# A different order of products, norms and block moves in a cross-attention and feed-forward kernel

## Chip, cores and metric

One core of one Trainium2 chip runs the whole program. The metric is the time of the execution on the device in microseconds (us), as the median of several runs; one more execution was profiled.

## The reference

For 32 batches of x (512 x 512) and ctx (512 x 512), all float32:

```python
q = layernorm(x) @ Wq.T + bq;  k = ctx @ Wk.T + bk;  v = ctx @ Wv.T + bv
x = x + softmax(q @ k.T) @ v
x = x + layernorm(x) @ (W + up_aux @ (lora_up @ (lora_down @ down_aux))).T + b
```

Neither layernorm has a weight, the scores aren't scaled, and the softmax runs over the 512 rows of ctx.

## The kernel before

**Products.** Every float32 product is made of three in the fast format fp32r: an operand is split into `hi` (rounded) and `lo` (the rest), and hi x hi, hi x lo and lo x hi are summed. `product` does this for one output tile of 128 rows by 512 columns: four chunks of 128 (index c) times three matmuls (lines 876 to 878), 12 matmuls. A batch b has five stages of four such products (tiles j): `g` (G = M x normed x, where M holds Wq and Wk multiplied together once), `scores`, `v`, `ffn` and `output`. `ffn(b - 1)` is done in the step of batch b, ahead of `output(b)`. TensorE's order in a step is G 0 to 3, v(0), scores 0 to 3, v(1) to v(3), ffn 0 to 3 of the batch before, output 0 to 3. `g` and `v` share two PSUM banks (`bank_gv`), `ffn` and `output` two others (`bank_af`); `scores` has four (`bank_s`). A product writes a bank again once its `lo` has been made, so g(2) waits for `g_lo_set` of tile 0, g(3) for that of tile 1.

**Splits.** ScalarE makes `hi` (`hi_of_g`, `hi_of_v`, `hi_of_p`, `hi_of_x1`, `hi_of_xn`, `hi_of_ctx`), VectorE makes `lo` of g, v and p (`lo_of_g`, `lo_of_v`, `lo_of_p`; the last reads two operands in SBUF), POOL makes `lo` of ctx, xn and x1 (`lo_of_ctx`, `lo_of_xn`, `lo_of_x1`). The name `gT_lo` in the trace is g's lo part.

**Norms.** The first norm of batch b + 1 is made in step b: `stats_of_x` of four tiles on VectorE, `rstd_of_x` on POOL (one power and one product for all four tiles, so it waits for all four statistics), `norm_of_x` on ScalarE. `dot_of_x` on VectorE gives a per-row number that goes into the softmax's shift. Second norm, of batch b, follows `output(j)`: `x1_and_its_stats` on VectorE, `rstd_of_x1` on POOL, `norm_of_x1` on ScalarE.

**Transposes.** Normed x (xn), the probabilities (p) and the second normed x (x1) are turned in blocks of 32 x 32 by VectorE (`turn_xn`, `turn_p`, `turn_x1`) into `x_blocks` or `p_blocks`, and `move_blocks` on SyncE's queue puts the blocks in place with 16 DMAs of 64 KB for each. xn and x1 share `x_blocks`, p has `p_blocks`. The moves land on the semaphores `xnT_in`, `pT_in`, `x1T_in`.

**Order.** All order is written out by hand: each engine has a function `step(third, slot, first, last)` that lists its work for a batch, and a semaphore for each kind of result. An engine takes its list strictly in turn, so what stands behind a wait waits too. `every_batch` calls `step` for the first batch, then in a loop of ten rounds with three steps each (slots 1, 2, 0), then for the last. `output(0)` and `output(1)` wait for `y_of(b - 1, 2)` and `y_of(b - 1, 3)` on VectorE, which stand behind `lo_of_p`; `ffn(2)` and `ffn(3)` wait for `y_of(b - 1, 0)` and `y_of(b - 1, 1)`.

Of the kernel before, what the change touches and what calls it, by code (L numbers as in the profile page):

```python
# [12 lines left out]
Q = 32  # L13
# [4 lines left out]
def xattn_ffn_kernel(nc, x, ctxT, wq, wk, wkT, wvT, wT, bq, bk_column, bk, bv, b_ffn,  # L18
# [11 lines left out]
    with ExitStack() as stack:  # L30
# [29 lines left out]
        p_blocks = sb("p_blocks", [P, NQ, NT, NT, Q])  # L60
        x_blocks = sb("x_blocks", [P, NQ, NT, NT, Q])
# [11 lines left out]
        wkT_raw = p_blocks[:, :, :, :, :].rearrange("p d c j r -> p d (c j r)")  # L73
        spare = x_blocks[:, :, :, :, :].rearrange("p d c j r -> p d (c j r)")
# [156 lines left out]
        def _(sp):  # L231
# [46 lines left out]
            def step(third, slot, first=False, last=False):  # L278
# [10 lines left out]
                if not first:  # L289
                    sp.wait_ge(x1_turned, count(b - 1, NT - 1))  # L290
                    move_blocks(x_blocks, x1T_lo, x1T_in)
                if not last:
                    sp.wait_ge(ctx_lo_set, count(b, NT - 1))
                    load_ctx(b + 1)
                if not first:
                    sp.wait_ge(p_turned, count(b - 1, NT - 1))
                    move_blocks(p_blocks, pT_lo, pT_in)
                if not last:
                    sp.wait_ge(g_done, count(b, NT - 1))
                    sp.wait_ge(xn_turned, count(b, NT - 1))  # L300
                    move_blocks(x_blocks, xnT_lo, xnT_in)
# [12 lines left out]
        def _(act):  # L314
# [3 lines left out]
            def norm_of_x(b, slot, j, first=False):  # L318

                if first:  # L320
                    act.wait_ge(offset_set, 1)
                    to = row[:, j, :]
                else:
                    act.wait_ge(offset_set, b + 1)
                    act.wait_ge(dot_set, count(b, NT - 1))
                    if j >= 2:
                        act.wait_ge(xn_turned, count(b - 1, j - 2))
                    to = row[:, 2 + j % 2, :]
# [48 lines left out]
            def step(third, slot, first=False, last=False):  # L377
# [50 lines left out]
                if first:  # L428
                    act.wait_ge(ctx_in, DMA)
                    for c in range(NT):  # L430
                        hi_of_ctx(b, c)
                hi_of_g(2)
                hi_of_g(3)
# [4 lines left out]
                elif not last:  # L438
                    norm_of_x(b + 1, next_slot, 0)
                    norm_of_x(b + 1, next_slot, 1)  # L440
                hi_of_v(0)
# [12 lines left out]
                if not first and not last:  # L454
                    norm_of_x(b + 1, next_slot, 2)
# [5 lines left out]
                elif not last:  # L461
                    norm_of_x(b + 1, next_slot, 3)
                hi_of_v(2)
                if first:
                    first_hi_of_p(2)
                    norm_of_x(b + 1, next_slot, 2)
                hi_of_v(3)
# [10 lines left out]
                if not last:  # L478
# [19 lines left out]
        def _(pool):  # L498
# [76 lines left out]
            def step(third, slot, first=False, last=False):  # L575
                b = third * 3 + slot
                next_slot, past_slot = (slot + 1) % 3, (slot + 2) % 3
                if first:
# [4 lines left out]
                    pool.wait_ge(bias_in, 2 * DMA)  # L583
                else:
                    for j in range(NT):
                        add_b(b - 1, past_slot, j)
                if not last:
                    rstd_of_x(b + 1)
                    q_dot_bk_of(b + 1, next_slot)
                for j in range(NT):  # L590
                    add_bv(b, slot, j)
                if not first:
                    for c in range(NT):
                        lo_of_x1(b - 1, c)
                if not last:
                    for c in range(NT):
                        lo_of_ctx(b + 1, c)
                    lo_of_xn(b + 1, 0)
                rstd_of_x1(b, 0)
                if not last:  # L600
                    lo_of_xn(b + 1, 1)
                rstd_of_x1(b, 1)
                if not last:
                    lo_of_xn(b + 1, 2)
                    lo_of_xn(b + 1, 3)
                rstd_of_x1(b, 2)
                rstd_of_x1(b, 3)
# [6 lines left out]
        def _(dve):  # L614
# [22 lines left out]
            def dot_of_x(b, slot, j):  # L637
                if j:
                    dve.wait_ge(dot_set, count(b, j - 1))
                elif not (isinstance(b, int) and b == 0):  # L640
                    dve.wait_ge(dot_set, count(b - 1, NT - 1))
# [7 lines left out]
            def turn_p(b, j):  # L649
                dve.wait_ge(p_set, count(b, j))  # L650
                turn(p_blocks, j, row[:, j % 2, :], p_turned)

            def turn_xn(b, j):
                dve.wait_ge(xn_set, count(b, j))
                turn(x_blocks, j, row[:, 2 + j % 2, :], xn_turned)

            def turn_x1(b, j):
                dve.wait_ge(xn1_set, count(b, j))
                if j == 0:

                    dve.wait_ge(xnT_in, (b + 1) * MOVES)
                turn(x_blocks, j, row[:, j % 2, :], x1_turned)
# [65 lines left out]
            def step(third, slot, first=False, last=False):  # L728
# [31 lines left out]
                def stats_and_dot(j):  # L760
                    if not last:
                        stats_of_x(b + 1, next_slot, j)
                        dot_of_x(b + 1, next_slot, j)

                def turn_next(j):
                    if not last:
                        if j == 0 and not first:

                            dve.wait_ge(x1T_in, b * MOVES)
# [9 lines left out]
                if not first:  # L779
                    turn_x1(b - 1, 3)  # L780
                    stats_and_dot(0)
# [5 lines left out]
                if not first:  # L787
                    stats_and_dot(1)
# [6 lines left out]
                if not first:  # L795
                    stats_and_dot(2)
                lo_of_g(3)
                if not first:
                    stats_and_dot(3)
                else:  # L800
                    wf_sums()
                lo_of_v(0)
                if first:
                    split_of_wf()
                maximum(0)
                maximum(1)
                if not first:
                    turn_p(b, 0)
                    turn_next(0)
                maximum(2)  # L810
                if not first:
                    turn_p(b, 1)
                    turn_next(1)
# [3 lines left out]
                if not first:  # L817
                    turn_p(b, 2)
                    turn_p(b, 3)
                lo_of_v(1)  # L820
                if first:
                    first_lo_of_p(1)
                    for j in range(NT):
                        stats_and_dot(j)
                    turn_next(0)
                    turn_next(1)
                else:
                    turn_next(2)
# [4 lines left out]
                else:  # L833
                    turn_next(3)
                lo_of_v(3)
                if first:
                    first_lo_of_p(3)
                    turn_next(3)
                for j in range(NT):
# [30 lines left out]
        def _(pe):  # L870
# [62 lines left out]
            def step(third, slot, first=False, last=False):  # L933
# [19 lines left out]
                def v(j):  # L953
                    if j == 0:
                        pe.wait_ge(ctx_lo_set, count(b, NT - 1))
                        if first:
                            pe.wait_ge(wv_lo_set, NT)
# [7 lines left out]
                def scores(j):  # L965
# [4 lines left out]
                    elif not first:  # L970
                        pe.wait_ge(p_set, count(b - 1, j))

# [36 lines left out]
                v(0)  # L1009
                for j in range(NT):  # L1010
                    scores(j)
                    if first and j >= 2:
                        first_pT(j - 2)
                for j in range(1, NT):
# [77 lines left out]
```

## Time and profile before

| | |
|---|---|
| median of 3 runs | 1920.61 us (1919.59 to 1921.64) |
| the profiled execution | 1916.23 us; its span, first to last instruction, 1914.3 us |
| mean granted TensorE clock | 0.986 of full speed |
| busy: TensorE matmul | 1822.0 us (95% of the span) |
| busy: VectorE, POOL, ScalarE | 1184.7 (62%), 978.9 (51%), 745.4 (39%) |
| DMA | 205.53 MB, 45.5% of 16 engines' span |

Busy shares are means over five stages that have different limits. Matmul ends are modelled: a row of 0.39 us is followed by the next start 0.227 later. What counts for TensorE is the distance from one start to the next.

### The profile page before, as it was taken

Reading aid. Unit: us, or ns where it says so; the run is one execution under the profiler, and the core shown is the slowest. Engines: PE = TensorE matmul, PEld = TensorE weight load, DVE = VectorE, ACT = ScalarE, POOL = GpSimd, SP = SyncE. Lnnn points to the kernel's source line nnn. Section 1 sums busy time; section 2 is a strip of 40 time slices with the busy share of each in tenths; the row PEclk is TensorE's granted clock in tenths of the full one; section 3 lists DMA queues with packets and bytes.
Section 4 is the critical chain, followed back from the end, with each engine's and each line's share of the span. In section 5 each row is a group of like instructions: output and inputs, shape, how many; then the busy total and the mean of one; then the engine's idle time right before and its main releaser. Section 6 shows DMA issues by size and latency. Waiting matters only on the chain.

```text
span 1914.3 us, 26081 instructions
## 1 busy us (share of the span) xinstructions
PE 1822.0 (95%) x7820; PEld 1468.7 (77%) x7820; DVE 1184.7 (62%) x2713; ACT 745.4 (39%) x1313; POOL 978.9 (51%) x1094
## 2 busy tenths in 40 slices
PE   7899999999999999999999999999999999999998
PEld 5677778777788777788777787777787777787787
DVE  5666555666656666556666655665656666556654
ACT  5344343443343433343433443433434433434431
POOL 3365454555454555454654554654545554545551
PEclk8989999999999999999999999999999999999999
DMA  5234544444444445444445454445444445444432
GB/s 182 64 90 114 123 99 108 100 113 117 107 113 110 94 113 123 101 119 89 113 108 130 98 122 82 113 114 110 112 107 101 110 118 110 110 110 99 113 74 66
DMA packets 843235, 205.53 MB, mean 107 GB/s; under 512 B 790794, under 2 KB 790794, under 8 KB 843168
## 3 DMA queue, kind: packets, MB, share of 16 engines
q1 hardware_dynamic: 843168, 204.90, 45.5%
q14 instruction: 57, 0.47, 0.1%
q8 instruction: 10, 0.16, 0.0%
HBM read 73.71 MB, written 33.55 MB: 56 GB/s over the span
## 4 chain that ended last, share of the span: by engine, by line
PE 42%; issue 26%; DVE 15%; POOL 12%; ACT 3%; SPq 1%; DMA 0%; DVEq 0%; POOLq 0%; ACTq 0%
PE bank_af L876 5%; PE bank_af L878 5%; PE bank_af L877 5%; PE bank_gv L876 5%; PE bank_gv L877 5%; PE bank_gv L878 5%; POOL ctx_lo L533 4%; PE bank_s L878 4%; PE bank_s L876 4%; PE bank_s L877 4%; POOL x1T_lo L543 3%; DVE stats L719 2%; DVE x_sb L716 2%; DVE stats L628 2%; DVE gT_lo L734 2%
## 5 line engine op out<-in xcount | busy, mean ns | idle before, releaser
L538 POOL TENSOR_TENSOR xnT_lo<-xnT_lo,xnT_hi 128x512 fp32r<-128x512 f32 x124 | 158.5, 1289 | 367.1 <-ACT xnT_hi L416 367.1
L876 PE MATMUL bank_gv<-xnT_hi,m_hi 128*128 128x512 f32 x512 | 216.1, 422 | 69.7 <-DVE gT_lo L734 41.3
L533 POOL TENSOR_TENSOR ctx_lo<-ctx_raw,ctx_hi 128x512 fp32r<-128x512 f32 x128 | 163.0, 1308 | 231.7 <-ACT ctx_hi L316 231.7
L646 DVE STREAM_TRANSPOSE x_blocks<-row 128x512 f32<-128x512 f32 x248 | 172.8, 697 | 129.2 <-ACT row L374 100.8
L620 DVE TENSOR_TENSOR v_lo<-bank_gv,v_hi 128x512 fp32r<-128x512 f32 x128 | 88.4, 691 | 218.5 <-ACT v_hi L388 218.5
L876 PE MATMUL bank_af<-v_hi,pT_hi 128*128 128x512 f32 x512 | 200.9, 392 | 8.0 <-DVE v_lo L620 5.4
L877 PE MATMUL bank_gv<-xnT_lo,m_hi 128*128 128x512 f32 x512 | 205.7, 402 | 0.0
L878 PE MATMUL bank_gv<-xnT_hi,m_lo 128*128 128x512 f32 x512 | 205.3, 401 | 0.0
L876 PE MATMUL bank_af<-wf_hi,x1T_hi 128*128 128x512 f32 x512 | 200.0, 391 | 1.9 <-DVE x1T_lo L620 1.9
L877 PE MATMUL bank_af<-v_lo,pT_hi 128*128 128x512 f32 x512 | 200.0, 391 | 0.0
L878 PE MATMUL bank_af<-v_hi,pT_lo 128*128 128x512 f32 x512 | 200.0, 391 | 0.0
L878 PE MATMUL bank_af<-wf_hi,x1T_lo 128*128 128x512 f32 x512 | 199.7, 390 | 0.0
L877 PE MATMUL bank_af<-wf_lo,x1T_hi 128*128 128x512 f32 x512 | 199.7, 390 | 0.0
L876 PE MATMUL bank_gv<-wv_hi,ctx_hi 128*128 128x512 f32 x512 | 199.6, 390 | 0.0
L876 PE MATMUL bank_s<-ctx_hi,gT_hi 128*128 128x512 f32 x512 | 199.3, 389 | 0.0
L878 PE MATMUL bank_gv<-wv_hi,ctx_lo 128*128 128x512 f32 x512 | 199.2, 389 | 0.0
L877 PE MATMUL bank_gv<-wv_lo,ctx_hi 128*128 128x512 f32 x512 | 199.2, 389 | 0.0
L878 PE MATMUL bank_s<-ctx_hi,gT_lo 128*128 128x512 f32 x512 | 199.2, 389 | 0.0
L877 PE MATMUL bank_s<-ctx_lo,gT_hi 128*128 128x512 f32 x512 | 199.2, 389 | 0.0
L876 PEld LDWEIGHTS bank_gv<-xnT_hi,m_hi 128*128 128x128 f32 x512 | 99.2, 194 | 129.3 <-DVE gT_lo L734 54.8
L416 ACT ACTIVATE xnT_hi<-xnT_lo 128x512 fp32r<-128x512 f32 x124 | 68.1, 620 | 268.8 <-DMA xnT_lo<-x_blocks 268.8
L563 POOL TENSOR_TENSOR x_sb<-x_sb,b_rows 128x512 f32<-128x512 f32 x128 | 169.8, 1359 | 2.3 <-issue 2.3
(118 smaller groups left out, 3653.9 us busy)
## 6 DMA issues: line engine op xcount, KB each, us to landing
x_sb<-in_x SPq DMA_DIRECT2D x128, 256.0 KB, 3.2
ctx_raw<-in_ctxT SPq DMA_DIRECT2D x32, 1024.0 KB, 5.4
out<-x_sb SPq DMA_DIRECT2D x128, 256.0 KB, 2.2
xnT_lo<-x_blocks SPq DMA_DIRECT2D x496, 64.0 KB, 2.1
x1T_lo<-x_blocks SPq DMA_DIRECT2D x496, 64.0 KB, 2.1
pT_lo<-p_blocks SPq DMA_DIRECT2D x496, 64.0 KB, 2.1
x_sb<-in_wq SPq DMA_DIRECT2D x4, 256.0 KB, 5.1
x_sb<-in_wk SPq DMA_DIRECT2D x4, 256.0 KB, 5.5
```

The source lines that it names most:

```text
L416: act.activation(xnT_hi[:, c, :], full(xnT_lo[:, c, :]), ACT.Identity).then_inc(xnT_hi_set, 1)
L533: pool.tensor_tensor(ctx_lo[:, c, :], ctx_raw[:, c, :], full(ctx_hi[:, c, :]), ALU.subtract).then_inc(ctx_lo_set, 1)
L538: pool.tensor_tensor(xnT_lo[:, c, :], full(xnT_lo[:, c, :]), full(xnT_hi[:, c, :]), ALU.subtract).then_inc(xnT_lo_set, 1)
L543: pool.tensor_tensor(x1T_lo[:, c, :], full(x1T_lo[:, c, :]), full(x1T_hi[:, c, :]), ALU.subtract).then_inc(x1T_lo_set, 1)
L563: pool.tensor_tensor(x_sb[:, slot, j, :], x_sb[:, slot, j, :], b_rows[:, :], ALU.add).then_inc(x1b_set, 1)
L620: dve.tensor_tensor(lo, whole, full(hi), ALU.subtract).then_inc(done, 1)
L628: dve.bn_stats(stats[:, j, :], x_sb[:, slot, j, :]).then_inc(stats_set, 1)
L646: dve.transpose(blocks[:, :, :, j, :], source.rearrange("p (c d r) -> p d c r", d=NQ, r=Q)).then_inc(done, 1)
L716: dve.scalar_tensor_tensor(x_sb[:, slot, j, :], bank_af[j % 2][:, :], inv_sum[:, j:j + 1], x_sb[:, slot, j, :], ALU.mult, ALU.add).then_in ...
L876: pe.matmul(bank_[:, :], l_hi, r_hi, start=(c == 0), stop=False)
L877: pe.matmul(bank_[:, :], l_hi, r_lo, start=False, stop=False)
L878: last = pe.matmul(bank_[:, :], l_lo, r_hi, start=False, stop=(c == NT - 1))
```

## The change

- **TensorE**: v(0) moves behind scores. The order of a step is G, scores, four V tiles, FFN, output. scores(0) takes over v(0)'s wait for `ctx_lo`.
- **SyncE**: the moves of xn now stand between those of x1 (second norm, of b - 1) and those of p; the load of ctx goes ahead of them. x1 and p now share one buffer (`rows_blocks`), xn has its own (`xn_blocks`). `turn_p` of tile 0 waits for the x1 moves, `turn_x1` of tile 0 for the p moves.
- **VectorE**: in the G stage it makes the statistics 0 and 1 ahead of `lo_of_g(1)`, 2 and 3 ahead of `lo_of_g(2)`, and `turn_next(0)` (that is `turn_xn(b + 1, 0)`) behind it, the turns 1 and 2 behind `lo_of_g(3)`, 3 behind `maximum(0)`. The dots move to the V stage.
- **ScalarE**: `norm_of_x(b + 1, ., 0)` comes ahead of `hi_of_g(2)`, 1 and 2 ahead of `hi_of_g(3)`, 3 behind it; `hi_of_v(0)` behind the probabilities; the four `hi_of_xn` ahead of `hi_of_v(3)`.
- **POOL**: a step is now `add_b`, `rstd_of_x`, `add_bv`, `lo_of_x1`, `lo_of_xn`, `q_dot_bk_of`, `lo_of_ctx`, and then the four `rstd_of_x1`.

The first step keeps most of its order. The diff, with context cut and renamings of buffers in the set-up left out:

```diff
@@ -57,8 +57,9 @@
         ctx_raw = sb("ctx_raw", [P, NT, S])
-        p_blocks = sb("p_blocks", [P, NQ, NT, NT, Q])
-        x_blocks = sb("x_blocks", [P, NQ, NT, NT, Q])
+        rows_blocks = sb("rows_blocks", [P, NQ, NT, NT, Q])
+        xn_blocks = sb("xn_blocks", [P, NQ, NT, NT, Q])
         row = sb("row", [P, NT, D])
@@ -286,19 +287,18 @@
                         load_x(b + 1, (slot + 1) % 3, j)
-                if not first:
-                    sp.wait_ge(x1_turned, count(b - 1, NT - 1))
-                    move_blocks(x_blocks, x1T_lo, x1T_in)
-                if not last:
                     sp.wait_ge(ctx_lo_set, count(b, NT - 1))
                     load_ctx(b + 1)
                 if not first:
-                    sp.wait_ge(p_turned, count(b - 1, NT - 1))
-                    move_blocks(p_blocks, pT_lo, pT_in)
+                    sp.wait_ge(x1_turned, count(b - 1, NT - 1))
+                    move_blocks(rows_blocks, x1T_lo, x1T_in)
                 if not last:
                     sp.wait_ge(g_done, count(b, NT - 1))
                     sp.wait_ge(xn_turned, count(b, NT - 1))
-                    move_blocks(x_blocks, xnT_lo, xnT_in)
+                    move_blocks(xn_blocks, xnT_lo, xnT_in)
+                if not first:
+                    sp.wait_ge(p_turned, count(b - 1, NT - 1))
+                    move_blocks(rows_blocks, pT_lo, pT_in)
                 if not first:
@@ -322,7 +322,7 @@
                     act.wait_ge(offset_set, b + 1)
-                    act.wait_ge(dot_set, count(b, NT - 1))
+                    act.wait_ge(dot_set, count(b - 1, NT - 1))
                     if j >= 2:
@@ -429,16 +429,21 @@
                         hi_of_ctx(b, c)
+                elif not last:
+                    norm_of_x(b + 1, next_slot, 0)
                 hi_of_g(2)
+                if not first and not last:
+                    norm_of_x(b + 1, next_slot, 1)
+                    norm_of_x(b + 1, next_slot, 2)
                 hi_of_g(3)
...
                 elif not last:
-                    norm_of_x(b + 1, next_slot, 0)
-                    norm_of_x(b + 1, next_slot, 1)
-                hi_of_v(0)
+                    norm_of_x(b + 1, next_slot, 3)
+                if first:
+                    hi_of_v(0)
                 probabilities(0)
@@ -451,19 +456,20 @@
                 probabilities(3)
-                if not first and not last:
-                    norm_of_x(b + 1, next_slot, 2)
+                if not first:
+                    hi_of_v(0)
                 hi_of_v(1)
...
                     norm_of_x(b + 1, next_slot, 1)
-                elif not last:
-                    norm_of_x(b + 1, next_slot, 3)
                 hi_of_v(2)
...
                     norm_of_x(b + 1, next_slot, 2)
+                elif not last:
+                    for c in range(NT):
+                        hi_of_xn(c)
                 hi_of_v(3)
@@ -475,7 +481,7 @@
                         hi_of_p(c)
-                if not last:
+                if first:
                     for c in range(NT):
@@ -581,30 +587,30 @@
                     pool.wait_ge(bias_in, 2 * DMA)
+                    for j in range(NT):
+                        add_bv(b, slot, j)
+                    rstd_of_x(b + 1)
                 else:
                     for j in range(NT):
                         add_b(b - 1, past_slot, j)
+                    if not last:
+                        rstd_of_x(b + 1)
+                    for j in range(NT):
+                        add_bv(b, slot, j)
+                    for c in range(NT):
+                        lo_of_x1(b - 1, c)
+                    if not last:
+                        for c in range(NT):
+                            lo_of_xn(b + 1, c)
                 if not last:
-                    rstd_of_x(b + 1)
                     q_dot_bk_of(b + 1, next_slot)
+                    for c in range(NT):
+                        lo_of_ctx(b + 1, c)
+                if first:
+                    for c in range(NT):
+                        lo_of_xn(b + 1, c)
                 for j in range(NT):
-                    add_bv(b, slot, j)
-                if not first:
-                    for c in range(NT):
-                        lo_of_x1(b - 1, c)
-                if not last:
-                    for c in range(NT):
-                        lo_of_ctx(b + 1, c)
-                    lo_of_xn(b + 1, 0)
-                rstd_of_x1(b, 0)
-                if not last:
-                    lo_of_xn(b + 1, 1)
-                rstd_of_x1(b, 1)
-                if not last:
-                    lo_of_xn(b + 1, 2)
-                    lo_of_xn(b + 1, 3)
-                rstd_of_x1(b, 2)
-                rstd_of_x1(b, 3)
+                    rstd_of_x1(b, j)
             every_batch(pool, step)
@@ -638,7 +644,8 @@
                 elif not (isinstance(b, int) and b == 0):
-                    dve.wait_ge(dot_set, count(b - 1, NT - 1))
+                    dve.wait_ge(xn_turned, count(b - 1, NT - 1))
                 dve.tensor_tensor_reduce(row[:, 2 + j % 2, :], x_sb[:, slot, j, :], u_rows[:, :], 1.0, 0.0,
@@ -648,18 +655,21 @@
                 dve.wait_ge(p_set, count(b, j))
-                turn(p_blocks, j, row[:, j % 2, :], p_turned)
+                if j == 0:
+                    dve.wait_ge(x1T_in, b * MOVES)
+                turn(rows_blocks, j, row[:, j % 2, :], p_turned)
             def turn_xn(b, j):
                 dve.wait_ge(xn_set, count(b, j))
-                turn(x_blocks, j, row[:, 2 + j % 2, :], xn_turned)
+                turn(xn_blocks, j, row[:, 2 + j % 2, :], xn_turned)
             def turn_x1(b, j):
                 dve.wait_ge(xn1_set, count(b, j))
-                if j == 0:
-                    dve.wait_ge(xnT_in, (b + 1) * MOVES)
-                turn(x_blocks, j, row[:, j % 2, :], x1_turned)
+                if j == 0 and not (isinstance(b, int) and b == 0):
+                    dve.wait_ge(pT_in, b * MOVES)
+                turn(rows_blocks, j, row[:, j % 2, :], x1_turned)
             def y_of(b, slot, j):
@@ -757,16 +767,22 @@
                     lo_of(pT_lo[:, :, tile(j)], spread(bank_s[j]), pT_hi[:, :, tile(j)], pT_lo_set)
-                def stats_and_dot(j):
+                def stats_of_next(j):
                     if not last:
+                        if j == 0:
+                            dve.wait_ge(q_dot_set, b + 1)
                         stats_of_x(b + 1, next_slot, j)
+                def dot_of_next(j):
+                    if not last:
                         dot_of_x(b + 1, next_slot, j)
...
                         if j == 0 and not first:
-                            dve.wait_ge(x1T_in, b * MOVES)
+                            dve.wait_ge(xnT_in, b * MOVES)
                         if j == 0 and first:
@@ -778,14 +794,16 @@
                     turn_x1(b - 1, 3)
-                    stats_and_dot(0)
+                    stats_of_next(0)
+                    stats_of_next(1)
                 else:
...
                 if not first:
-                    stats_and_dot(1)
+                    stats_of_next(2)
+                    stats_of_next(3)
                 else:
@@ -793,49 +811,57 @@
                 if not first:
-                    stats_and_dot(2)
+                    turn_next(0)
                 lo_of_g(3)
                 if not first:
-                    stats_and_dot(3)
+                    turn_next(1)
                 else:
                     wf_sums()
-                lo_of_v(0)
-                if first:
+                if first:
+                    lo_of_v(0)
                     split_of_wf()
+                else:
+                    turn_next(2)
                 maximum(0)
+                if not first:
+                    turn_next(3)
                 maximum(1)
                 if not first:
                     turn_p(b, 0)
-                    turn_next(0)
                 maximum(2)
                 if not first:
                     turn_p(b, 1)
-                    turn_next(1)
                 else:
...
                     turn_p(b, 3)
+                    lo_of_v(0)
                 lo_of_v(1)
...
                     for j in range(NT):
-                        stats_and_dot(j)
+                        stats_of_next(j)
                     turn_next(0)
                     turn_next(1)
                 else:
-                    turn_next(2)
+                    dot_of_next(0)
                 lo_of_v(2)
...
                 else:
-                    turn_next(3)
+                    dot_of_next(1)
+                    dot_of_next(2)
                 lo_of_v(3)
...
                     turn_next(3)
+                    for j in range(NT):
+                        dot_of_next(j)
+                else:
+                    dot_of_next(3)
                 for j in range(NT):
@@ -951,10 +977,9 @@
                 def v(j):
-                    if j == 0:
+                    if j == 0 and first:
                         pe.wait_ge(ctx_lo_set, count(b, NT - 1))
-                        if first:
-                            pe.wait_ge(wv_lo_set, NT)
+                        pe.wait_ge(wv_lo_set, NT)
                     if j < 2:
@@ -969,6 +994,8 @@
                         pe.wait_ge(p_set, count(b - 1, j))
+                        if j == 0:
+                            pe.wait_ge(ctx_lo_set, count(b, NT - 1))
                     def g_chunk(c):
@@ -1006,11 +1033,14 @@
                                   ).then_inc(wf_done, 1)
-                v(0)
+                if first:
+                    v(0)
                 for j in range(NT):
...
                         first_pT(j - 2)
+                if not first:
+                    v(0)
                 for j in range(1, NT):
```

## Rows read from the trace of the kernel before

**Rows 1.** TensorE's waits: who waited for whom, us in total, times, longest.
```profile
PE bank_gv L876 <- DVE gT_lo L734: 41.3, 29, 2.4
```

**Rows 2.** TensorE's timeline: start and length in us, instruction, [idle before <- releaser].
```profile
902.67 0.39 PE L876 MATMUL bank_af<-v_hi,pT_hi 128*128 128x512 f32 x1
...
913.55 0.39 PE L876 MATMUL bank_gv<-xnT_hi,m_hi 128*128 128x512 f32 x1
...
915.47 0.50 PE L876 MATMUL bank_gv<-xnT_hi,m_hi 128*128 128x512 f32 x1 [0.41 <-POOL xnT_lo L538]
...
924.20 0.50 PE L876 MATMUL bank_gv<-xnT_hi,m_hi 128*128 128x512 f32 x1 [1.07 <-DVE gT_lo L734]
...
972.53 0.50 PE L876 MATMUL bank_gv<-xnT_hi,m_hi 128*128 128x512 f32 x1 [0.41 <-POOL xnT_lo L538]
...
979.62 0.50 PE L876 MATMUL bank_gv<-xnT_hi,m_hi 128*128 128x512 f32 x1 [2.16 <-DVE gT_lo L734]
...
1032.30 0.50 PE L876 MATMUL bank_gv<-xnT_hi,m_hi 128*128 128x512 f32 x1 [0.42 <-POOL xnT_lo L538]
...
1494.17 0.50 PE L876 MATMUL bank_gv<-xnT_hi,m_hi 128*128 128x512 f32 x1 [0.42 <-POOL xnT_lo L538]
...
1552.75 0.50 PE L876 MATMUL bank_gv<-xnT_hi,m_hi 128*128 128x512 f32 x1 [0.43 <-POOL xnT_lo L538]
```

**Rows 3.** Windows: engines' busy us, granted TensorE clock, DMA share, GB/s.
```profile
980.80:984.00 3.20, 3.20 (x9) 2.52 (x8) 2.88 (x11) 0.00 (x0) 0.69 (x1) 0.50 0.47 82
...
1501.00:1505.00 4.00, 3.63 (x15) 2.69 (x16) 3.74 (x10) 0.65 (x1) 2.11 (x2) 1.00 0.28 49
```

**Rows 4.** VectorE's timeline, the first batch, an ordinary step and a loop turn.
```profile
46.80 1.64 DVE L642 CUSTOM_DVE_ANT_0 row<-x_sb,u_rows 128x512 f32<-128x512 f32 x1
...
905.64 0.75 DVE L716 SCALAR_TENSOR_TENSOR x_sb<-bank_af,inv_sum,x_sb 128x512 f32<-128x512 f32 x1 [2.09 <-PE bank_af L878]
...
907.56 0.14 DVE L725 TENSOR_SCALAR minus_mean<-mean_var 128x1 f32<-128x1 f32 x1
...
919.04 0.71 DVE L734 SCALAR_TENSOR_TENSOR gT_lo<-bank_gv,g_bias,gT_hi 128x512 fp32r<-128x512 f32 x1
...
920.14 0.71 DVE L646 STREAM_TRANSPOSE x_blocks<-row 128x512 f32<-128x512 f32 x1 [0.39 <-ACT row L374]
...
920.77 0.65 DVE L628 BATCH_NORM_STATS2 stats<-x_sb 128x6 f32<-128x512 f32 x1
...
921.94 1.53 DVE L642 CUSTOM_DVE_ANT_0 row<-x_sb,u_rows 128x512 f32<-128x512 f32 x1
...
923.41 0.74 DVE L734 SCALAR_TENSOR_TENSOR gT_lo<-bank_gv,g_bias,gT_hi 128x512 fp32r<-128x512 f32 x1
...
930.08 0.15 DVE L634 TENSOR_SCALAR minus_mean<-mean_var 128x1 f32<-128x1 f32 x1
...
930.14 0.68 DVE L642 CUSTOM_DVE_ANT_0 row<-x_sb,u_rows 128x512 f32<-128x512 f32 x1
...
956.32 2.50 DVE L620 TENSOR_TENSOR pT_lo<-pT_lo,pT_hi 128x512 fp32r<-128x512 f32 x4 [1.17 <-ACT pT_hi L403]
...
978.22 0.71 DVE L646 STREAM_TRANSPOSE x_blocks<-row 128x512 f32<-128x512 f32 x1 [2.80 <-issue]
```

**Rows 5.** ScalarE's timeline of an ordinary step.
```profile
918.27 0.67 ACT L383 ACTIVATE gT_hi<-bank_gv,g_bias 128x512 fp32r<-128x512 f32 x1
...
932.11 1.52 ACT L329 ACTIVATE row<-x_sb,offset,rstd 128x512 f32<-128x512 f32 x2 [4.17 <-POOL offset L517]
...
955.65 2.20 ACT L403 ACTIVATE pT_hi<-pT_lo 128x512 fp32r<-128x512 f32 x4 [3.96 <-DMA pT_lo<-p_blocks]
```

**Rows 6.** POOL's timeline, the first batch and an ordinary step.
```profile
43.21 6.35 POOL L533 TENSOR_TENSOR ctx_lo<-ctx_raw,ctx_hi 128x512 fp32r<-128x512 f32 x4 [18.49 <-ACT ctx_hi L316]
...
950.21 5.05 POOL L533 TENSOR_TENSOR ctx_lo<-ctx_raw,ctx_hi 128x512 fp32r<-128x512 f32 x4 [7.09 <-ACT ctx_hi L316]
```

**Rows 7.** SyncE's queue, the moves of p in an ordinary step.
```profile
943.44 10.70 SPq L250 DMA_DIRECT2D pT_lo<-p_blocks  x16
```

More of the change, by code:

```diff
@@ L72, in xattn_ffn_kernel @@
         bq_rows, bk_rows = b_rows[:, :], bv_rows[:, :]
-        wkT_raw = p_blocks[:, :, :, :, :].rearrange("p d c j r -> p d (c j r)")
-        spare = x_blocks[:, :, :, :, :].rearrange("p d c j r -> p d (c j r)")
+        wkT_raw = rows_blocks[:, :, :, :, :].rearrange("p d c j r -> p d (c j r)")
+        spare = xn_blocks[:, :, :, :, :].rearrange("p d c j r -> p d (c j r)")
         up_sb, t1_sb, t2_sb = spare[0:UDIM, 0, :], spare[0:RANK, 1, :], spare[0:UDIM, 2, :]
@@ L586, in step @@
                         add_b(b - 1, past_slot, j)
-                if not last:
-                    rstd_of_x(b + 1)
-                    q_dot_bk_of(b + 1, next_slot)
-                for j in range(NT):
-                    add_bv(b, slot, j)
-                if not first:
+                    if not last:
+                        rstd_of_x(b + 1)
+                    for j in range(NT):
+                        add_bv(b, slot, j)
                     for c in range(NT):
                         lo_of_x1(b - 1, c)
+                    if not last:
+                        for c in range(NT):
+                            lo_of_xn(b + 1, c)
                 if not last:
+                    q_dot_bk_of(b + 1, next_slot)
                     for c in range(NT):
                         lo_of_ctx(b + 1, c)
-                    lo_of_xn(b + 1, 0)
-                rstd_of_x1(b, 0)
-                if not last:
-                    lo_of_xn(b + 1, 1)
-                rstd_of_x1(b, 1)
-                if not last:
-                    lo_of_xn(b + 1, 2)
-                    lo_of_xn(b + 1, 3)
-                rstd_of_x1(b, 2)
-                rstd_of_x1(b, 3)
+                if first:
[3 more added lines that the diff above has]
+                    rstd_of_x1(b, j)
             every_batch(pool, step)
@@ L838, in step @@
                     turn_next(3)
+                    for j in range(NT):
+                        dot_of_next(j)
+                else:
+                    dot_of_next(3)
                 for j in range(NT):
```

## The prediction

> **What bounds the kernel now.** I read the page first (TensorE is busy 95% of the span), then the list of waits, then the timeline of each engine over one batch, and last the clock by windows. A batch is 20 products of 12 matmuls. Four output products without a wait run from 902.67 to 913.55, so a product takes 2.72 us and a batch at least 20 x 2.72 = 54.4. From one G stage to the next the trace has 915.47, 972.53 and 1032.30 [rows 2]: an ordinary step takes 57.06, and one that begins a new round of the loop 59.77. The ordinary step thus idles 2.7: in G0 TensorE waits for `xnT_lo`, ahead of G3 for `gT_lo`, and G3 starts at 924.20 where 913.55 + 3 x 2.72 = 921.71 would be possible, about half of it lost in either [rows 1, 2]. The third step is longer because VectorE stands still 2.80 where the loop turns ("issue") [rows 4]; G2 then waits 2.16, and a little later the clock is at 0.50, which is 1.2 of 2.4 GHz [rows 2, 3]. Of nine such steps with a wait of 2.1 to 2.4 (all but the first round's), seven had a fall like this and two none, as at 1501; the one from 1494.17 to 1552.75 took 58.58 [rows 2, 3]. A fall costs 59.77 - 58.58 = 1.2; half of the 3.2 us shown at 0.50, 1.6, bounds it from above.
>
> TensorE is the bound and has 2.7 us a step to give back, at most 30 x 2.7 = 81. Everything turns on whether the new order feeds it.
>
> **Part 1: the waits that go.** The next batch's `xnT` is now split during V and FFN, so G0 finds it ready, and POOL's `rstd_of_x1` no longer stands between two splits: the whole chain of second norm runs right behind `output`. G0's stall goes (about 1.3 a step). The dots leave VectorE's G stage, 1.53 for the one at 921.94 [rows 4].
>
> **Part 2: G stage, worked out.** Let t = 0 be the start of G0, the end of `output(3)`; G1, G2, G3 start at 2.72, 5.44, 8.16, scores(0) at 10.88.
> - An `output` product's result reaches VectorE 0.25 after its end (905.64 against 902.67 + 2.72), and the x1 chain takes 2.06, to the end of 907.56 [rows 2, 4]. x1(3): 0.25 to 2.3. `turn_x1(2)`, 0.63 to the next instruction (920.14 to 920.77): to 2.95.
> - `hi_of_g(0)` at 2.94, `lo_of_g(0)` 0.77 behind it [rows 4, 5] at 3.7, to 4.4: G2 doesn't wait. `turn_x1(3)` is behind `norm_of_x1(3)`, which ScalarE starts at 3.65: 4.5 to 5.1.
> - stats(0), stats(1): 1.17 each (920.77 to 921.94) [rows 4], to 7.45. `lo_of_g(1)`, 0.74, ends at 8.2: G3 starts at 8.25 instead of 8.16, with a slower first matmul, and ends at 11.08.
> - stats(2), stats(3) begin at 8.1 and end at 10.4. First norm needs all four: from the last `minus_mean` (ends 930.23) over POOL's power and product to ScalarE's norm at 932.11 it is 1.88 [rows 4, 5]. Norm(0) can start only at 12.3.
> - On ScalarE `hi_of_g(2)` is now **behind norm(0)**. Its product is done at 8.2, but it starts at 13.05 (1.52 for two norms, so 0.76 each [rows 5]); `lo_of_g(2)` 13.8 to 14.5.
> - v(0) no longer shields scores: scores(0) starts at 11.08, has its third chunk to begin at 12.44 and waits until 14.55, 1.9 idle.
> - `hi_of_g(3)` is behind norm(1) and norm(2), and norm(2) waits for `turn_next(0)`, which VectorE has behind `lo_of_g(2)`: turn 14.45 to 15.1, norm(2) 15.2 to 15.95, hi 15.95, lo 16.7 to 17.4. The fourth chunk waits until 17.45, 2.1 idle. Scores(0) ends at 18.25 instead of 13.6: **4.65 lost**.
> The ordinary step is so 54.4 + 4.65 = 59.0 against 57.06: +1.95. Where the loop turns, VectorE's 2.8 stands at t = 2.3; part is absorbed, the chain is 1.9 later (5.07 instead of 2.3 for the first turn, less what VectorE waited for G0 and norm(3)), so 60.9; the mean before is (7 x 59.77 + 2 x 58.58)/9 = 59.5: +1.4. I give each chain +-0.3.
>
> **Part 3: moves and the second split.** Count from E, the end of scores(0). `turn_next(3)` is behind `maximum(0)`: E + 1.95. SyncE issues the 16 moves of `xn` in 10.7 and then the 16 of `p`, 10.7; issue to ScalarE's `hi_of_p` is 12.2 (943.44 to 955.65) [rows 5, 7]. The first split of p is so at E + 1.95 + 10.7 + 12.2 = E + 24.9 on ScalarE, E + 25.6 on VectorE. output(0) starts 11 products behind E, E + 29.9, and needs y(2), queued behind the four `lo_of_p` (2.5 in all, then 0.7, nearly that of 905.64) [rows 4]: E + 28.8. The late move alone is hidden, with 1.1 to spare. The x1 moves and loads of x and ctx are issued ahead and are long over.
> But on POOL, `lo_of_ctx` has moved. Before it ran 950.21 to 955.26, ahead of the `lo_of_p` at 956.32 [rows 4, 6]. Now POOL starts `lo_of_xn` when v(2) is out, E + 17.75; four of them 5.05, with the dots that VectorE now has there some 1.3 more, q_dot 1.0, so `lo_of_ctx` starts near E + 25, together with `lo_of_p`. What two such streams do to each other stands in the first batch: the dot at 46.80 took 1.64, where the one at 930.14 took 0.68, while POOL's four ctx subtractions took 6.35, not 5.05 [rows 4, 6]; one follows the other, at 6.35/4 = 1.6 a pair. Four `lo_of_p` then last between 2.5 + 2.7 (half of POOL's work is over) and 4 x 1.6, with the wait for the subtraction in progress before them; y(2) ends between E + 31.5 and E + 33.0. output(0) waits **1.6 to 3.1**, I take 2.4, near the middle as the two streams start within a microsecond. The last batch has no ctx, so 29 steps.
> The Trainium skill (SBUF — State Buffer, Who interferes with whom) has the same rule: a VectorE instruction with two SBUF inputs and a GpSimd one that reads SBUF exclude each other, one with at most one SBUF input is free. By it the statistics and `lo_of_g` of part 2 keep their lengths beside `add_b`; a lock on all of VectorE would put another 1.0 on each of four statistics, over 100 us.
>
> **Sum.** Ordinary 20 x 1.95 = 39; loop turn 9 x 1.4 = 12; output 29 x 2.4 = 70; falls of the clock: both gaps (2 x 2 with 0.8 between; 2.4) are like those of 2.1 to 2.4, so 2 x 29 x 7/9 x 1.2 = 53. First loop step and last step: 0 (the last saves 1.3, the first may lose 2). Together 174. The profiled execution, 1916.2 (span 1914.3), becomes 2090; the median of the runs lies 4.4 higher: 2094.
>
> **Rivals.**
> - *Both waits, clock stays up*: each single gap in front is under 2.16, and below some length gaps do nothing (the 1.07 ones). 1920.6 + 121 = 2042, 2020 to 2065. Against it: the two in front are 4.0 in 4.8. The Trainium skill (TensorE: Matmul & The Clock Gate, HAM oscillation) lets the clock fall when a wait is long enough, not with each; by that alone either time can be. 0.15.
> - *Front wait only*: the two subtraction streams miss each other because POOL is a few microseconds earlier or later than I put it. 1920.6 + 51 + 27 = 1999, 1970 to 2025. For it: my POOL times rest on ties of 0.1; against: lo_of_ctx takes 5 us, so it must miss by that. 0.25.
> - *Faster*: ScalarE is given norm(0) before G2 ends, so nothing stands before `hi_of_g(2)`, and the 2.7 a step come back: 1920.6 - 78 = 1843. It decides at the last statistics: they would have to be done at t = 8.4, not 10.4, for the step to break even. VectorE's work from t = 0.25 to there, without any wait, is 2.06 + 2 x 0.63 + 2 x 0.7 + 4 x 1.17 = 9.4, so they can't be. 0.03; no change, 0.02.
> - *More*: y(0) slips behind the slowed dots and ffn(2) waits too, or the clock stays down longer; above 2125. 0.05.
> My forecast: 0.50, with 2065 to 2125 of its own. The range takes in the second case and most of the third: 1985 to 2130. Faster by over 0.2% (about what a measurement here tells from no change) 0.03, within it 0.02, slower 0.95.
>
> **What would show it.** No waits of TensorE on `xnT_lo` in G0; two on `gT_lo` in scores(0), 1.9 and 2.1; norm_of_x(0) on ScalarE released by POOL's offset ahead of `hi_of_g(2)`; an idle gap before output(0) that VectorE's x_sb ends, with `lo_of_p` over 1.2 each; clock at 0.50 in spots of most steps; ordinary steps of 61 to 64. Wrong if scores(0) goes through, if `lo_of_p` stays 2.5 for four, or if the clock stays at 1.00.

## The result: 12% slower, and the profile after

The changed kernel takes 2157.34 us (2152.11 to 2160.82, four runs) against 1920.1 for the kernel before: 1.1234 times the time before, 95% interval 1.1208 to 1.1261. The profiled execution has a span of 2159.0 (before 1914.3) and a mean granted clock of 0.934 (before 0.986). I had forecast 2094, and a range up to 2130.

TensorE's waits in the profile after (who waited for whom, us in total, times, longest), and its line of the page's first part. They answer to [rows 1]:

```profile
PE 1930.3 (89%) x7820; PEld 1540.6 (71%) x7820; DVE 1374.8 (64%) x2713; ACT 745.3 (35%) x1313; POOL 1043.5 (48%) x1094
...
PE bank_s L902 <- DVE gT_lo L744: 108.1, 60, 1.9
PE bank_af L902 <- DVE x_sb L677: 77.0, 30, 2.6
PE bank_gv L902 <- DVE gT_lo L744: 19.6, 19, 4.4
```

Two waits in each of 30 steps on `gT_lo` in scores (bank_s), one on y ahead of output(0) (bank_af), and the old ones in G (bank_gv) nearly gone; `xnT_lo` holds G0 once, in the second batch. That is the picture forecast. TensorE's timeline after, an ordinary step and a loop turn, against [rows 2]:

```profile
1019.07 0.63 PE L902 MATMUL bank_af<-v_hi,pT_hi 128*128 128x512 f32 x1 [2.56 <-DVE x_sb L677]
1045.91 0.50 PE L902 MATMUL bank_s<-ctx_hi,gT_hi 128*128 128x512 f32 x1 [1.71 <-DVE gT_lo L744]
1048.82 0.50 PE L902 MATMUL bank_s<-ctx_hi,gT_hi 128*128 128x512 f32 x1 [1.94 <-DVE gT_lo L744]
1083.91 0.62 PE L902 MATMUL bank_af<-v_hi,pT_hi 128*128 128x512 f32 x1 [2.56 <-DVE x_sb L677]
...
1103.03 0.50 PE L902 MATMUL bank_gv<-xnT_hi,m_hi 128*128 128x512 f32 x1 [0.92 <-DVE gT_lo L744]
1106.65 0.50 PE L902 MATMUL bank_gv<-xnT_hi,m_hi 128*128 128x512 f32 x1 [0.59 <-DVE gT_lo L744]
1112.74 0.50 PE L902 MATMUL bank_s<-ctx_hi,gT_hi 128*128 128x512 f32 x1 [1.67 <-DVE gT_lo L744]
1115.64 0.80 PE L902 MATMUL bank_s<-ctx_hi,gT_hi 128*128 128x512 f32 x1 [1.94 <-DVE gT_lo L744]
1151.92 0.50 PE L902 MATMUL bank_af<-v_hi,pT_hi 128*128 128x512 f32 x1 [2.56 <-DVE x_sb L677]
```

The waits in scores(0) were to be 1.9 and 2.1 and are 1.7 and 1.9; the one ahead of output(0) was to be 2.4 and is 2.56. But the ordinary step takes 1083.91 - 1019.07 = 64.84, the one with the loop turn 68.01. Matmuls of 0.62, 0.63 or 0.80 at a restart, not 0.50, tell that the clock is down there already; behind 1048.82 it fell three matmuls later, at 1050. Two windows behind the waits (busy us of each engine, clock, DMA share, GB/s), like [rows 3]:

```profile
1050.00:1054.00 4.00, 4.00 (x13) 3.10 (x12) 1.44 (x3) 1.09 (x3) 0.00 (x0) 0.57 0.19 33
1117.00:1121.00 4.00, 4.00 (x11) 3.04 (x10) 1.58 (x3) 0.91 (x3) 0.00 (x0) 0.50 0.10 18
```

How the front wait comes about, on ScalarE and VectorE in the step with the loop turn (start, length, instruction, [idle before <- releaser]), like [rows 4, 5]:

```profile
1110.51 0.81 ACT L329 ACTIVATE row<-x_sb,offset,rstd 128x512 f32<-128x512 f32 x1 [7.67 <-POOL offset L523]
1111.23 0.67 ACT L383 ACTIVATE gT_hi<-bank_gv,g_bias 128x512 fp32r<-128x512 f32 x1
...
1113.42 0.81 ACT L329 ACTIVATE row<-x_sb,offset,rstd 128x512 f32<-128x512 f32 x1 [0.82 <-DVE xn_blocks L653]
1114.14 0.67 ACT L383 ACTIVATE gT_hi<-bank_gv,g_bias 128x512 fp32r<-128x512 f32 x1
```

```profile
1108.80 0.14 DVE L640 TENSOR_SCALAR minus_mean<-mean_var 128x1 f32<-128x1 f32 x1
...
1111.93 0.75 DVE L744 SCALAR_TENSOR_TENSOR gT_lo<-bank_gv,g_bias,gT_hi 128x512 fp32r<-128x512 f32 x1 [2.98 <-ACT gT_hi L383]
...
1114.84 0.75 DVE L744 SCALAR_TENSOR_TENSOR gT_lo<-bank_gv,g_bias,gT_hi 128x512 fp32r<-128x512 f32 x1 [1.54 <-ACT gT_hi L383]
```

ScalarE stands idle 7.67 in norm(0) for the last statistics (1108.80) with `hi_of_g(2)` ready behind it; `hi_of_g(3)` then stands behind norm(2), which waits for the turn. The other place, VectorE's four `lo_of_p` and the y behind them, and POOL's two groups of subtractions at the same time, answering to the `lo_of_p` of [rows 4] and to [rows 6]:

```profile
1076.55 6.70 DVE L626 TENSOR_TENSOR pT_lo<-pT_lo,pT_hi 128x512 fp32r<-128x512 f32 x4
1083.18 1.28 DVE L677 TENSOR_TENSOR x_sb<-bank_af,x_sb 128x512 f32<-128x512 f32 x2
```

```profile
1068.98 6.42 POOL L544 TENSOR_TENSOR xnT_lo<-xnT_lo,xnT_hi 128x512 fp32r<-128x512 f32 x4 [7.12 <-ACT xnT_hi L416]
...
1076.35 6.36 POOL L539 TENSOR_TENSOR ctx_lo<-ctx_raw,ctx_hi 128x512 fp32r<-128x512 f32 x4
```

`lo_of_p` and `lo_of_ctx` start 0.2 us apart; the first takes 6.70 instead of 2.50, the second 6.36 instead of 5.05.

**The sum by places.** A fall of the clock shows as a row of matmuls 0.427 apart; its loss is their time less 0.227 each. In the steps from output(0) to output(0):

| | before | after | more, measured | more, forecast |
|---|---|---|---|---|
| 20 ordinary steps, mean | 57.14 | 64.94 | 7.80 | 6.2 |
| of it waits and restarts | | | 4.62 | 4.35 |
| of it falls | 0 | 3.18 (40 falls) | 3.18 | 1.9 |
| 9 loop turns, mean | 59.54 | 68.08 | 8.54 | 5.6 |
| of it waits and restarts | | | 5.83 | 5.0 |
| of it falls | 1.21 (7 falls) | 3.92 (18 falls) | 2.71 | 0.7 |
| up to output(0) of the second batch | 148.2 | 162.0 | 13.9 | 0 |

20 x 7.80 + 9 x 8.54 + 13.9 = 247, and 2 are saved at the end: the 245 between the spans (the medians lie 237 apart; the profiled execution was the longest of the four). Of the 71 that my 174 lacks, the clock has 88.0 - 43.3 = 45, the stretch up to output(0) of the second batch 14, the waits 144.9 - 131.7 = 13, less the 2 saved.

### The profile page after: what moved, and what is told of

It reads as the page before. It is cut to its first block and busy times, and to the rows that moved or that the text cites. A ratio compares the mean times of both kernels' runs of the same rounds, so it can differ in the third digit from the quotient of the medians.

```text
span 2159.0 us, 26091 instructions
## 1 busy us (share of the span) xinstructions
PE 1930.3 (89%) x7820; PEld 1540.6 (71%) x7820; DVE 1374.8 (64%) x2713; ACT 745.3 (35%) x1313; POOL 1043.5 (48%) x1094
## 5 line engine op out<-in xcount | busy, mean ns | idle before, releaser
L902 PE MATMUL bank_s<-ctx_hi,gT_hi 128*128 128x512 f32 x512 | 232.7, 455 | 108.1 <-DVE gT_lo L744 108.1
L374 ACT ACTIVATE row<-x_sb,offset,rstd 128x512 f32<-128x512 f32 x128 | 104.2, 814 | 581.5 <-POOL offset L558 581.5
L544 POOL TENSOR_TENSOR xnT_lo<-xnT_lo,xnT_hi 128x512 fp32r<-128x512 f32 x124 | 197.7, 1626 | 217.6 <-ACT xnT_hi L416 217.6
L549 POOL TENSOR_TENSOR x1T_lo<-x1T_lo,x1T_hi 128x512 fp32r<-128x512 f32 x124 | 157.7, 1295 | 267.8 <-ACT x1T_hi L412 267.8
L554 POOL TENSOR_TENSOR rstd<-var_eps,minus_half 128x1 f32<-128x1 f32 x128 | 70.5, 550 | 445.2 <-DVE var_eps L733 445.2
L902 PEld LDWEIGHTS bank_s<-ctx_hi,gT_hi 128*128 128x128 f32 x512 | 111.6, 218 | 157.8 <-DVE gT_lo L744 133.9
L903 PE MATMUL bank_s<-ctx_lo,gT_hi 128*128 128x512 f32 x512 | 223.8, 437 | 0.0
L539 POOL TENSOR_TENSOR ctx_lo<-ctx_raw,ctx_hi 128x512 fp32r<-128x512 f32 x128 | 202.1, 1608 | 21.4 <-ACT ctx_hi L316 21.4
L653 DVE STREAM_TRANSPOSE rows_blocks<-row 128x512 f32<-128x512 f32 x248 | 174.9, 705 | 49.2 <-ACT row L374 24.1
L626 DVE TENSOR_TENSOR pT_lo<-pT_lo,pT_hi 128x512 fp32r<-128x512 f32 x124 | 203.6, 1699 | 0.0
```

The lines of the kernel that those rows point to most:

```text
L374: act.activation(row[:, j % 2, :], x_sb[:, slot, j, :], ACT.Identity, bias=offset1[:, j:j + 1], scale=rstd1[:, j:j + 1]).then_inc(xn1_set, 1)
L539: pool.tensor_tensor(ctx_lo[:, c, :], ctx_raw[:, c, :], full(ctx_hi[:, c, :]), ALU.subtract).then_inc(ctx_lo_set, 1)
L544: pool.tensor_tensor(xnT_lo[:, c, :], full(xnT_lo[:, c, :]), full(xnT_hi[:, c, :]), ALU.subtract).then_inc(xnT_lo_set, 1)
L549: pool.tensor_tensor(x1T_lo[:, c, :], full(x1T_lo[:, c, :]), full(x1T_hi[:, c, :]), ALU.subtract).then_inc(x1T_lo_set, 1)
L554: pool.tensor_tensor(rstd1[:, j:j + 1], var_eps1[:, j:j + 1], minus_half[:, :], ALU.pow).then_inc(rstd1_set, 1)
L626: dve.tensor_tensor(lo, whole, full(hi), ALU.subtract).then_inc(done, 1)
```

## Experiments

Each starts from the changed kernel, the last three (7 to 9) from it with both edits of experiment 5; ratios are to the kernel before. My theory is ScalarE's order in front and two subtraction streams behind; the rivals are the product order in front, the late moves of p behind.

**1. The conversions of G ahead of the norms.** (In these cuts the conditions on `first` and `last` are left out where they don't change.) On ScalarE, then on VectorE:

```diff
-norm_of_x(b + 1, next_slot, 0)
 hi_of_g(2)
-norm_of_x(b + 1, next_slot, 1)
-norm_of_x(b + 1, next_slot, 2)
 hi_of_g(3)
+norm_of_x(b + 1, next_slot, 0)
+norm_of_x(b + 1, next_slot, 1)
+norm_of_x(b + 1, next_slot, 2)
...
 lo_of_g(2)
-turn_next(0)
 lo_of_g(3)
+turn_next(0)
 turn_next(1)
```

> The changed kernel with one edit: ScalarE makes hi_of_g(2) and hi_of_g(3) ahead of the three norms, and VectorE makes lo_of_g(3) ahead of the first turn. Theory (ScalarE's queue: the norm ahead of hi_of_g(2) waits for the last statistics): both waits in scores(0), 1.7 and 1.9 us, and the fall of the clock behind them go, 4.4 + 1.9 = 6.3 us in 29 steps, about 1973 us; the wait ahead of output(0) stays at 2.6. Rival (the product order: without v(0) between G and scores there is no time for the last split): a wait of over 1 us stays in scores(0), and the time is above 2080.

Measured 1964.53 us, 1.0236 (1.0219 to 1.0254): 193 less than changed. The list of waits has no bank_s row any more. What is left (waits; and the group of `lo_of_p`, busy us and mean ns):

```profile
PE bank_af L900 <- DVE x_sb L676: 82.2, 30, 2.9
PE bank_gv L900 <- DVE gT_lo L743: 17.8, 19, 3.4
...
L625 DVE TENSOR_TENSOR pT_lo<-pT_lo,pT_hi 128x512 fp32r<-128x512 f32 x124 | 162.5, 1368 | 43.7 <-ACT pT_hi L403 43.7
```

TensorE's order is untouched and the front waits are gone, so the product order alone isn't their cause. The other wait stays, as expected: 2.72 in most steps.

**2. Only one conversion ahead.**

```diff
-norm_of_x(b + 1, next_slot, 0)
 hi_of_g(2)
+norm_of_x(b + 1, next_slot, 0)
 norm_of_x(b + 1, next_slot, 1)
```

> The changed kernel with only hi_of_g(2) put ahead of norm(0) on ScalarE; hi_of_g(3) stays behind three norms. Theory: the wait of scores(0) ahead of its third chunk goes, the one ahead of the fourth grows from 1.9 to about 2.9, since norm(0) still starts at the same time and the rest of the chain hangs on it; 4.65 becomes 3.0, falls of the clock stay: 2157 - 29 x 1.65 = about 2109 us. Rival (the wait for the statistics is what counts, whatever stands behind it): both waits go, near 1973 us.

Measured 2058.92 us, 1.073 (1.0704 to 1.0757). TensorE's timeline:

```profile
1063.24 0.57 PE L901 MATMUL bank_s<-ctx_hi,gT_hi 128*128 128x512 f32 x1 [2.78 <-DVE gT_lo L743]
1098.30 0.50 PE L901 MATMUL bank_af<-v_hi,pT_hi 128*128 128x512 f32 x1 [2.56 <-DVE x_sb L676]
```

The wait is as forecast, one of 2.78 for two. The time is 50 us under my number, by the clock: behind the front wait it fell in 21 of 30 steps with 29.8 us lost (changed: 30 and 56.6), and behind the untouched wait of 2.56 ahead of output(0) in 10 with 13.2 lost (changed: 30 and 46.5), together 60 less.

**3. The product order undone.** On TensorE, ScalarE and VectorE v(0) and its split go back ahead of scores; TensorE's part:

```diff
+v(0)
 for j in range(NT):
     scores(j)
-v(0)
 for j in range(1, NT):
```

> The changed kernel with v(0) back ahead of scores on all three engines, all else as changed. Theory (ScalarE's order, not the product order, makes the wait): v(0) writes the bank of G2 and so waits itself for lo_of_g(2), some 3.4 us after G3; behind it scores(0) hardly waits. About 3.7 us of 4.65 stay, 29 x 0.9 = 26 us less, about 2131 us. Rival (the lost shield is the cause): the waits in front are gone, near 1973 us.

Measured 2125.77 us, 1.1078 (1.1058 to 1.1097), 32 less than changed.

```profile
1028.92 0.47 PE L899 MATMUL bank_gv<-wv_hi,ctx_hi 128*128 128x512 f32 x1 [3.16 <-DVE gT_lo L741]
1066.34 0.50 PE L899 MATMUL bank_af<-v_hi,pT_hi 128*128 128x512 f32 x1 [2.88 <-DVE x_sb L674]
```

The wait moves from scores(0) to v(0), whose bank holds G2 until its split. Putting v(0) back returns 32 of the 237 us, so v(0) behind scores is a small part of the loss beside ScalarE's order.

**4. The two subtraction streams kept apart.** POOL waits before `lo_of_ctx`:

```diff
+if not first:
+    pool.wait_ge(pT_lo_set, count(b, NT - 1))
 for c in range(NT):
     lo_of_ctx(b + 1, c)
```

> The changed kernel with one wait more: POOL begins lo_of_ctx only when the four lo_of_p are done. Theory (the two subtraction streams, each with two operands in SBUF, take turns): lo_of_p goes back from 1.70 to 0.62 us each, the wait ahead of output(0) of 2.56 us and the clock's fall behind it go, 2.4 + 1.7 = 4.1 us in 29 steps, about 2038 us. Rival (the moves of p come too late behind those of xn): lo_of_p starts as late as before, the wait stays, 2157 us or more.

Measured 2022.85 us, 1.0541 (1.0524 to 1.0559), 134 less. Waits and groups:

```profile
PE bank_s L904 <- DVE gT_lo L746: 109.2, 60, 1.9
...
L628 DVE TENSOR_TENSOR pT_lo<-pT_lo,pT_hi 128x512 fp32r<-128x512 f32 x124 | 77.2, 685 | 0.0
...
L539 POOL TENSOR_TENSOR ctx_lo<-ctx_raw,ctx_hi 128x512 fp32r<-128x512 f32 x128 | 162.5, 1300 | 101.0 <-DVE pT_lo L628 81.6 <-ACT ctx_hi L316 19.4
```

`lo_of_p` is back at 685 ns from 1699, the wait ahead of output(0) has left the list, and ScalarE's wait for the moves of p is 48.3 us in all, 44.7 in the changed kernel: they come when they came. The rival falls: they weren't late enough. The Trainium skill (SBUF — State Buffer, Who interferes with whom) states the mechanism: a VectorE instruction with two SBUF inputs and a GpSimd one that reads SBUF hold each other off. The trace agrees, with 1699 ns beside such a stream of POOL (GpSimd) and 685 apart from it.

**5. Both.**

> The two edits together, hi_of_g ahead of the norms and lo_of_ctx behind lo_of_p. Theory: the savings add, 2157 - 184 - 119 = 1854 us, below the kernel before; TensorE then waits only on gT_lo ahead of G2 and G3 where the loop turns. Rival (a third wait takes over, or the falls of the clock have another cause): above 1921 us.

Measured 1843.17 us, 0.9598 (0.958 to 0.9616): 4% faster than the kernel before.

```profile
PE bank_gv L902 <- DVE gT_lo L745: 18.0, 19, 3.5
...
PE bank_af L902 <- DVE x_sb L678: 2.4, 3, 1.1
```

Ordinary steps take 54.5 to 54.6 (the first two 55.4 and 55.5), twenty products and hardly anything else. So the new order does bring the gain of part 1, once an order on ScalarE and one on POOL are put right.

**6. The price of the clock.** Ten matmuls fill the gap ahead of output(0):

```diff
+if not first:
+    pe.wait_ge(v_lo_set, count(b, 2))
+    for _ in range(10):
+        pe.matmul(bank_gv[0][:, :], wf_hi[:, 0, 0:P], wf_hi[:, 1, :], start=True, stop=True)
 for j in range(NT):
     output(j)
```

> The changed kernel with ten matmuls (128x512, 0.227 us each, result thrown away) in the gap ahead of output(0), all else left. Theory (the clock falls because TensorE idles there, and the fall costs more than I gave it): the wait shrinks by what the fillers fill, output(0) starts when it did, the clock stays at 1.00 behind it, 30 x 1.7 = 51 us less, about 2106 us. Rival (the fall comes from something else, such as the waits in scores(0)): the falls stay, 2157 us.

Measured 2111.56 us, 1.1017 (1.0993 to 1.1042), 46 less, though output(0) starts no earlier: 2.97 behind the last FFN matmul, 2.95 in the changed kernel. A filler group, and the wait that is left of 77.0:

```profile
216.85 2.43 PE L1054 MATMUL bank_gv<-wf_hi 128*128 128x512 f32 x10
```

```profile
PE bank_af L902 <- DVE x_sb L677: 9.5, 30, 0.3
```

Falls in the output products went from 30 to none, those in scores stayed at 30. TensorE's idling brings the fall. The 46 us of the medians over 30 falls are 1.5 each. The spans differ by 50.6, of which 5.4 lie ahead of output(0) of the second batch and 3 in shorter falls behind scores(0); that leaves 1.4 for a fall, and the count in the changed kernel's matmuls gives 1.55.

**7. What is left at the loop turn.** With both edits, and on VectorE `lo_of_g(0)` ahead of the x1 turns, stats(1) behind `lo_of_g(1)`.

> The kernel with both edits, and on VectorE lo_of_g(0) ahead of the x1 turns and the second statistics behind lo_of_g(1). Theory (what is left of waits sits where the loop turns and VectorE stands 2.8 us): the waits of 0.9 and 0.6 us ahead of G2 and G3 in nine steps shrink by 0.6 each, 11 us less, 1832 us. Rival (the later turns and statistics push lo_of_g(3) past its chunk in the ordinary steps): slower than 1843 us.

Measured 1852.57 us, 0.9664 (0.9651 to 0.9677): slower than both edits alone.

```profile
PE bank_af L901 <- DVE x_sb L678: 18.8, 30, 1.8
...
PE bank_gv L901 <- DVE gT_lo L745: 7.7, 10, 4.0
```

The waits in G fall from 18.0 to 7.7, and a new one comes in every step ahead of output(0): 0.4 in ordinary steps, 0.8 where the loop turns, 18.8 in all. In an ordinary step the last statistics end 0.5 later than with both edits alone, and so do first norm, the turns, the moves of xn, and those of p behind them in SyncE's queue. This is the late move that was hidden before.

**8 and 9. The first step, and the statistics alone.** Experiment 8 puts `rstd_of_x1` between the `lo_of_xn` in the first step only; 9 also has stats(1) behind `lo_of_g(1)`.

> The kernel with both edits, and in the first step alone POOL's rstd_of_x1 again between the lo_of_xn, as it was before the change. Theory (the 14 us that the changed kernel loses up to output(0) of the second batch are in good part VectorE's wait of 12 us for second norm, which stands behind four lo_of_xn there): the wait of 3.5 us ahead of G2 of the second batch goes, with a fall of the clock 5 us less, 1838 us. Rival (the moves of xn set that start anyway): 1843 us.

> The same, and on VectorE the second statistics behind lo_of_g(1); the x1 turns stay where they were. Theory: the wait of 0.6 us ahead of G3 in nine loop turns goes, and as the last statistics end when they did, norm, turns and moves are not later: 9 x 0.6 = 5 us less than the run beside it, 1833 us. Rival (what made the reordering of turns and statistics slower was the statistics): above it, with a wait ahead of output(0) on x_sb.

Measured 1836.61 us, 0.9578 (0.9564 to 0.9591), and 1841.17, 0.9597 (0.9584 to 0.961). Waits of 8, then of 9:

```profile
PE bank_gv L909 <- DVE gT_lo L752: 14.7, 19, 1.2
...
PE bank_af L909 <- DVE x_sb L685: 1.9, 3, 1.0
```

```profile
PE bank_af L909 <- DVE x_sb L685: 9.7, 12, 1.4
PE bank_gv L909 <- DVE gT_lo L752: 9.5, 9, 1.2
```

In 8 the wait of 3.5 is gone, and 1836.6 is the lowest time of all kernels here (its ratio's interval overlaps those of experiments 5 and 9 at the edge). In 9 five us saved ahead of G3 come back as eight ahead of output(0). In an ordinary step the last statistics end 0.2 later, and the moves of p start later. SyncE's queue, of 8 (output(0) at 977.58), then of 9 (at 980.35):

```profile
1016.13 10.71 SPq L251 DMA_DIRECT2D pT_lo<-rows_blocks  x16
```

```profile
1019.10 10.73 SPq L251 DMA_DIRECT2D pT_lo<-rows_blocks  x16
```

They start 38.75 behind output(0) instead of 38.55, and the step takes 54.8 instead of 54.6. Where the loop turns, TensorE is earlier, p isn't, and a wait of 0.7 takes the place of the one saved.

## Why the prediction was wrong

**Direction and mechanism: right.** The front wait by ScalarE's queue (1.71 and 1.94 for 1.9 and 2.1), shown by experiments 1 and 2; the second by POOL and VectorE taking turns (6.70 for four `lo_of_p`, above the 6.4 that I had as the most; 2.56 ahead of output(0) for 2.4), shown by 4; the late moves hidden, but with little room, as 7 and 9 show.

**The step that failed: the price and the share of the falls of the clock.** I took 7/9 of them at 1.2 us, from nine loop turns before. After, both places in each of 29 steps have one, 58 falls at a mean of 1.7: 88 us more where I had 43 (the product in my sum is 54, not 53). The share was wrong because I carried over a count from one kind of gap to others. The price was wrong because it was a difference of whole steps: 59.77 - 58.58. In the steps without a fall something else was slow: the next bank's split came late too, and TensorE restarted G3 with a short wait and a slow first matmul, which a fall swallows. In the trace of before:

```profile
1501.30 0.50 PE L876 MATMUL bank_gv<-xnT_hi,m_hi 128*128 128x512 f32 x1 [2.19 <-DVE gT_lo L734]
...
1504.38 0.50 PE L876 MATMUL bank_gv<-xnT_hi,m_hi 128*128 128x512 f32 x1
```

G3 starts 3.08 after G2, not 2.72. Counted in the matmuls themselves a fall lost 1.55 before too (7 or 8 of them 0.427 apart instead of 0.227). My upper bound, half of a stretch that I had picked at 0.50, was none either: behind the loop turn after, falls lost 2.2 to 2.6, 13 matmuls instead of 8 at 1116. Experiment 6 shows that this is the clock's price: without the fall the same gap costs about 1.5 us less.

**The term that I set to nothing: the beginning.** Up to output(0) of the second batch the profiled execution lost 14, where my sum has 0. I had counted 29 steps with the new waits; the list of waits has 60 and 30, that is 30 steps, and the one that I left out has waits of 0.50 and 1.94 in scores(0), a fall of 2.6 behind them and 2.57 ahead of output(0), 7.6 together:

```profile
125.67 0.80 PE L902 MATMUL bank_s<-ctx_hi,gT_hi 128*128 128x512 f32 x1 [1.94 <-DVE gT_lo L744]
...
162.03 0.50 PE L902 MATMUL bank_af<-v_hi,pT_hi 128*128 128x512 f32 x1 [2.57 <-DVE x_sb L677]
```

With both edits that output(0) comes at 152.4 instead of 162.0. The first step's own order is a second part. There POOL's `rstd_of_x1` now stands behind four `lo_of_xn` that wait for moves, and VectorE waits for second norm; DVE's row, and TensorE's behind it:

```profile
105.87 0.71 DVE L653 STREAM_TRANSPOSE rows_blocks<-row 128x512 f32<-128x512 f32 x1 [12.33 <-ACT row L374]
```

```profile
112.52 0.80 PE L902 MATMUL bank_gv<-xnT_hi,m_hi 128*128 128x512 f32 x1 [4.41 <-DVE gT_lo L744]
```

I hadn't worked through the branch for `first`. With experiment 8 the same output(0) comes at 146.6, 5.9 earlier than with both edits alone, 4.3 of it behind the first batch's output(0) (medians 1843.2 and 1836.6). The kernel before has waits of its own on `xnT_lo` there, up to 5.1, so the parts don't simply add. And 3.6 of the 14 is there already at output(0) of the first batch (78.3 against 74.7), which experiment 6, with the same program up to that place, reached at 74.2: these runs don't show that this share is a cost of the change.

**Waits: 13 too small**, 4.62 for 4.35 in a step and 5.83 for 5.0 at the loop turn; with the falls an ordinary step takes 64.9, outside the 61 to 64 that I gave as a sign. Each restart has a slow first matmul (0.50 for 0.39), which I counted once or twice in a step.

**Rivals.** "Front wait only" was wrong: the two streams start 0.2 us apart. "Both waits, clock stays up" was wrong by all 58 falls. "More", at 0.05, is the case that came, by its second half: the clock down more; y(0) wasn't late.

## What to carry to other kernels

Ahead of a conversion that TensorE needs soon, put nothing on its engine that waits for a longer chain; a producer's queue decides more than the order of the products. Keep VectorE's and POOL's two-operand subtractions in SBUF apart in time, with a wait if need be: here one wait was worth 134 us. Price a wait of TensorE with its fall of the clock, counted from the matmuls at half speed and not from a difference of steps that hold other waits too.

## What was unexpected of the hardware

The same 2.56 us wait ahead of output(0) had a fall behind it in 30 of 30 steps in the changed kernel, at 1.5 us each, and in 10 of 30 in experiment 2, where only the waits in scores(0), some 30 us ahead of it, were changed. In experiment 1 a wait of 2.7 (2.9 in the first three steps) had 19 of 30. The length of one gap doesn't tell whether the clock falls. What does, these runs leave open. The Trainium skill (TensorE: Matmul & The Clock Gate, HAM oscillation) ties the fall to a wait that is long enough; these counts don't bear out a rule by the length of one wait, and the counts decide.
